# An eight-core transformer block: the identity matmuls in TensorE's planned waits of the rotary half are left out

### Which function is being tuned?

```python
x = x + _L0_attn_a_ref(_layernorm(x), wq, wk_down, wv_down, wk_up, wv_up, wo)
x = x + _L0_ffn_ref(_layernorm(x), w_gate, w_up, w_down)
x = x + _L0_attn_b_ref(_layernorm(x), Wq, bq, Wk, bk, Wv, bv, Wo, bo)   # the rotary half from here
x = x + _L0_ffn_ref(_layernorm(x), w_gate, w_up, w_down)

def _L0_ffn_ref(x, w_gate, w_up, w_down):
    gate, y = fp4_linear(x, w_gate), fp4_linear(x, w_up)
    return fp4_linear(silu(gate) * y, w_down)
```

### What does the change do?

The plan of the rotary half no longer notes any extra matmuls, so line 1611 issues none. The plan's order, its buffers and all other instructions stay. The latent half keeps its own.

```diff
     p.finish = p.run(banks, ("values",))
     for n, bank in enumerate(banks):
         p.open_at[("scores", *bank)] = p.done[("exp", *banks[n - SCORE_BANKS])] + 230 if n >= SCORE_BANKS else p.opened(("scores", *bank))
-    p.keep_warm(WARM)
     return p
```

### What does the profiler show before the change?

How to read it: one execution, slowest core, us unless ns; L and a number is a source line. 1 busy time by engine, 2 the same in 40 slices (tenths; PEclk the granted TensorE clock), 3 DMA queues, 4 the chain that set the end, 5 groups by cost and what they waited for, 6 DMA issues and landing times.

```text
span 743.7 us, 13368 instructions; the slowest of 8 cores (738.0 to 743.7 us)
## 1 busy us (share of the span) xinstructions
PE 710.0 (95%) x4182; PEld 403.4 (54%) x4182; DVE 555.0 (75%) x1356; ACT 372.9 (50%) x783; POOL 297.7 (40%) x347
## 2 busy tenths in 40 slices
PE   8899999999999999999899999999999999999997
PEld 4454555554445445453677887787553333354554
DVE  2366689999999998830389999997679999832543
ACT  3423434623555656687144446555265217697711
POOL 5221036714776876978433444544220000002120
PEclk9999999999999999999999999999999999999999
DMA  8551061030000000000130000000100000000000
GB/s 235 128 128 23 18 186 34 17 87 16 1 1 2 16 2 2 16 2 15 27 56 4 1 1 1 1 1 1 30 1 1 2 16 1 1 18 23 2 28 8
DMA packets 22302, 21.50 MB, mean 29 GB/s; under 512 B 8634, under 2 KB 16828, under 8 KB 22204
## 3 DMA queue, kind: packets, MB, share of 16 engines
q1 hardware_dynamic: 20988, 18.28, 9.9%
q0 software_dynamic: 768, 1.57, 0.9%
q10 hardware_dynamic: 480, 0.79, 0.5%
HBM read 11.29 MB, written 0.62 MB: 16 GB/s over the span
## 4 chain that ended last, share of the span: by engine, by line
PE 26%; DVE 12%; issue 7%; ACT 3%; POOL 2%; POOLq 0%; ACTq 0%; DVEq 0%
PE rotary_ps_out L1732 4%; PE rotary_ps_slot L1771 3%; PE rotary_ps_scores L1714 3%; PE rotary_ps_slot L1688 3%; PE rotary_ps_scores L1771 3%; PE rotary_ps_slot L1788 3%; DVE rotary_ps_slot L2067 2%; DVE rotary_piece_max L2065 2%; ACT rotary_probs L1822 2%; DVE rotary_h_work L2134 1%; PE rotary_ps_scores L1788 1%; PE rotary_ps_slot L1751 1%; DVE rotary_h_source L2153 1%; PE rotary_ps_slot L1780 1%; PE rotary_ps_slot L1747 1%
## 5 line engine op out<-in xcount | busy, mean ns | idle before, releaser
L1210 ACT ACTIVATE latent_probs<-latent_ps_scores 128x512 f32<-128x512 f32 (+1 forms) x320 | 148.6, 540 | 121.0 <-PE latent_ps_scores L1070 70.7
L1295 POOL TENSOR_TENSOR latent_both<-latent_probs 128x512 f32<-128x512 f32 (+2 forms) x144 | 157.9, 1117 | 65.4 <-ACT latent_probs L1210 64.6
L1355 DVE TENSOR_REDUCE latent_piece_max<-latent_ps_slot 128x1 f32<-128x512 f32 x192 | 119.5, 680 | 9.1 <-PE latent_ps_slot L1024 8.8
L1024 PE MATMUL latent_ps_slot<-latent_k_stack,latent_q_stack 96*128 96x512 f32 (+3 forms) x320 | 117.2, 414 | 2.6 <-issue 1.0
L1070 PE MATMUL latent_ps_scores<-latent_q_stack,latent_k_stack 98*128 98x512 f32 (+1 forms) x320 | 109.2, 397 | 1.1 <-ACT latent_probs L1210 0.8
L1822 ACT ACTIVATE rotary_probs<-rotary_ps_scores 128x512 f32<-128x512 f32 (+3 forms) x160 | 72.1, 550 | 51.2 <-PE rotary_ps_scores L1714 41.2
L1024 PEld LDWEIGHTS latent_ps_slot<-latent_k_stack,latent_q_stack 96*128 96x128 f32 x320 | 56.2, 189 | 49.3 <-DVE latent_piece_max L1355 20.5
L1070 PEld LDWEIGHTS latent_ps_scores<-latent_q_stack,latent_k_stack 98*128 98x128 f32 x320 | 59.6, 191 | 30.5 <-ACT latent_probs L1210 17.7
L1359 DVE CUSTOM_DVE_ANT_0 latent_ps_slot<-latent_ps_slot,future_q 128x128 f32<-128x128 f32 (+3 forms) x128 | 59.5, 514 | 18.7 <-PE latent_ps_slot L1024 18.6
L1094 PE MATMUL latent_ps_out<-latent_probs,latent_v_tiles 128*32 128x512 f32 (+3 forms) x640 | 66.7, 534 | 0.6 <-ACT latent_probs L1210 0.6
L2005 POOL TENSOR_TENSOR rotary_quantized<-rotary_h_work,rotary_h_scale 128x704 f32<-128x704 f32 x20 | 29.0, 1450 | 87.9 <-DVE rotary_h_work L2134 82.1
(11 more groups left out here) (254 smaller groups left out, 1206.7 us busy)
## 6 DMA issues: line engine op xcount, KB each, us to landing
latent_q_stack<-w_gate_up_T_high SPq DMA_DIRECT2D x28, 128.0 KB, 2.4
x_tok<-in_x SPq DMA_DIRECT2D x4, 512.0 KB, 10.5
latent_q_stack<-w_gate_up_T_low SPq DMA_DIRECT2D x14, 128.0 KB, 2.4
latent_inverse_all<-latent_inverse SPq DMA_DIRECT2D x28, 64.0 KB, 2.0
latent_k_stack<-latent_k_part POOLq DMA_DIRECT2D x24, 64.0 KB, 2.0
raw_gu<-in_w_gu SPq DMA_DIRECT2D x1, 1408.0 KB, 8.8
latent_probs<-in_wqT_a SPq DMA_DIRECT2D x1, 1024.0 KB, 9.9
latent_probs<-in_wo_a SPq DMA_DIRECT2D x1, 1024.0 KB, 10.5
```

The costliest lines, as they stand in the source:

```text
L1024: nc.tensor.matmul(out[:, 0:w], stacks.q[0:MROW, u % att.ring, row * P:(row + 1) * P], stacks.k[0:MROW, g % att.kv_groups, c * CH:c * CH + ...
L1210: nc.scalar.activation(probs[:, s % att.probs_slots, bank, off:], ps_s[number % SCORE_BANKS][:, off:], ACT.Exp, scale=att.scale).then_inc( ...
L1295: nc.gpsimd.tensor_tensor(both[:, a % SUM_BUFFERS, bank, off:], probs[:, 2 * pair % att.probs_slots, bank, off:], probs[:, (2 * pair + 1) ...
L1355: nc.vector.reduce_max(piece_max[:, u, row, c:c + 1], scored, AX_X).then_inc(slot_read, 1)
```

### How long did it take before?

| what | before |
|---|---|
| time, median of 3 runs | 744.56 us (744.38 to 761.76) |
| the profiled execution's own time | 745.5 us |
| span of the slowest core, and of all eight | 743.7 us; 738.0 to 743.7 us |
| busy: TensorE (PE) | 710.0 us, 95% |
| busy: VectorE (DVE) | 555.0 us, 75% |
| busy: ScalarE (ACT) | 372.9 us, 50% |
| busy: GpSimd (POOL) | 297.7 us, 40% |
| identity matmuls into the slot buffers (L1611) | 142, mean 382 ns, 39.1 us |
| matmuls of the rotary pieces (L1688) | 160, mean 385 ns, 55.3 us |
| VectorE's reads of the pieces, plain and masked (L2065, L2067) | 96, mean 676 ns; 64, mean 720 ns |
| mean granted TensorE clock of the slowest core | 0.989 |

### What happened to the run time?

Change in run time: +1.8%.

| | before | after |
|---|---|---|
| times, us | 744.38, 744.56, 749.22 | 758.07, 759.83 |
| ratio to before, 95% interval | | 1.018 (1.0122 to 1.0239) |
| profiled execution: time | 745.5 us | 759.83 us |
| spans of the eight cores | 738.0 to 743.7 us | 752.9 to 758.0 us |
| granted TensorE clock, by core | 0.988 to 0.995 | 0.944 to 0.952 |

The kernel became about 1.8% slower.

What follows compares the result with a forecast made beforehand. VectorE was taken to pace the piece stretches, a VectorE, ScalarE and GpSimd chain the tail, with TensorE at half clock in both; 8 us (tail) plus 4 (pieces) less 1 made 11 us slower: 756 us, range 749 to 763.

Steps and rivals of the forecast that it cites:

- Removing them shortens the chain almost nowhere: Whole kernel: the identity matmuls stand in TensorE's waits, so removing them gives back perhaps 1 us.
- The 1 us that was taken off for it: After 372 us, where TensorE itself was short of time: perhaps 1 us comes back, subtracted from the forecast cost.
- The tail, 8 us: Last tiles: projection, gate and up products, last down product at low clock cost 2 + 2.7 + 2.3, transposes 1 us.
- The piece stretches, 4 us: Where VectorE reads pieces: three returns to dense scores at the low clock, a part hidden, cost 4 us.
- the slow pieces cost nothing while VectorE reads them: Piece stretches: a piece at half speed, from 385 ns, still fits under its VectorE read of 676 to 720 ns.
- each return to dense work: Behind the pieces: each return to dense scores begins at the low clock for about 3.4 us, costing 1.7 us.
- The rival, that the time ends no slower because the pieces and transposes hold the clock by themselves: Tail too keeps its clock, and 15 identity matmuls between 372 and 391 us come back: 741 us; no separate chance.

### Why the prediction came out where it did

The main cause of the slowdown is TensorE's clock. The identity matmuls stood in waits and cost nothing there; without them the granted clock fell to 0.50, its level of 1.2 GHz, in and behind the three stretches of pieces and in the waits of the tail, and the matmuls that lie on the chain took up to twice as long: the last down product 5.46 us against 2.83 us, a query projection 3.57 us against 1.92 us. With only the tail's matmuls left in, 8.7 us are lost in the piece stretches (in which VectorE reads what TensorE makes and sets the pace) and 1.5 us in the tail (the last tiles, a chain through several engines); with only the pieces' left in, nothing is lost in the piece stretches and 7.8 us in the tail.

The forecast was 756 us, 1.5% slower; it came to 758.07 and 759.83 us, 1.8%. The time is nearer to the forecast than the parts are: the stretches lose 16.9 us in sum (medians of the cores) where 11 were forecast, and the slowest core's span grew by no more than 14.3 us, since the slowest core of before had lost time to falls of the clock of its own. That much is luck. Point by point:

- **Removing them shortens the chain almost nowhere: right.** In the stretches from 300 to 531 us, where 25 went, no time came back (the medians differ by 1.2 us and less, through falls of the clock that single cores have in both kernels: from 300 to 410 us the cores without one took 109.9 to 110.3 us before and 110.2 to 110.3 us after). The 1 us that was taken off for it was not there.
- **The tail, 8 us: close to the median of 8.5 us, and right in the parts that it names.** Forecast were 2 + 2.7 + 2.3 us for the projection, the gate and up products and the last down product, and 1 us for the transposes between them; measured on the slowest core were 1.7 + 2.5 + 2.6 us, and 0.6 us for each of two groups of transposes. Missed was a down product of an earlier tile, which had not been on the chain: VectorE's program has its add ahead of the next tile's rounding, so on four of the eight cores its delay of 1.8 us went into the chain. Those four lost 9.7 to 9.9 us in the tail, the other four 7.2 to 7.3 us.
- **The piece stretches, 4 us: half of what was measured, 8.4 us. This is the step that failed.** It was right that the slow pieces cost nothing while VectorE reads them: VectorE was busy 4.00 us of 4.00 at a clock of 0.50. But the sum allowed each return to dense work 3.4 us at the low clock, or 1.7 us, and only the second cost that much. In the first stretch the clock was at 0.50 from 533.9 us for 13.7 us, of which 8.5 us (539.02 to 547.5 us) were transposes and the projection of a chunk, with TensorE busy in nearly all of it; that cost 4.1 us. In the third it stayed for 23.9 us, nearly 5 us of them in scores and a projection, which cost 2.3 us. The 3.4 us had been read from another fall of the clock, near 361 us, and did not carry over. With nine identity matmuls put back between the first unit's pieces, the clock was 1.00 in the first stretch and all 4.1 us came back, which shows that the loss is the clock's and not the projection's own.
- **The rival, that the time ends no slower because the pieces and transposes hold the clock by themselves: refuted**, as the clock fell to 0.50 in the piece stretches and in the tail on all eight cores.

The Trainium skill's page "TensorE: Matmul & The Clock Gate" says in its Part 1, under "What's actually happening", that the low clock is the default and that activity releases it, with a state at 1.2 GHz and one at 2.4 GHz. The trace agrees as far as it goes: on the cores whose rows stand here every fall is to 0.50, and the windows with 0.61 or 0.73 are mixtures of 0.50 and 1.00. In its section "HAM oscillation — how this bites in real kernels" the same page of the Trainium skill describes a kernel in which each block of matmuls is followed by a wait and the next begins slow; the tail here is that case, with 5.46 us for 2.83 us. In the piece stretches the clock fell without such a wait: in the 4.00 us ahead of the fall at 534 us TensorE was busy for 2.70 us, and its longest idle stretch was 0.89 us.

What is not settled: why the clock stayed low for 8.5 us of dense work in one place (transposes, pieces and a projection) and came back within the 6.6 us of gate and up products in another. The two differ in the kinds of their matmuls, and nothing run here separates these.

### What carries over to other kernels?

Where an engine waits and its work stands on the chain as soon as it resumes, what it does in the wait is not free to leave out: price each block behind a wait, or behind a stretch in which TensorE has little to do, at the low clock for as long as it lasts, and not for a fixed short time. That is an upper bound: here one block of 8.5 us ran at it to its end, another came back to full speed within 6.6 us. Look for such blocks also where another engine sets the pace and TensorE looks busy; nine matmuls of about 0.22 us put there were worth 4.1 us. And check what an engine's program has ahead of the chain's next step: a slower job that was off the chain can come onto it through such a neighbour.

### What did the runs show that was not expected?

The same thin stretch does not always bring the clock down. Between 358 and 364 us, where core 6 of before had come to 0.50 with TensorE busy 0.85 us of 2, core 4 of after kept 1.00 with less:

```profile
358.00:360.00 2.00, 0.62 (x24) 0.35 (x16) 0.00 (x0) 1.08 (x2) 0.00 (x0) 1.00 0.00 0
360.00:362.00 2.00, 1.66 (x8) 1.48 (x9) 0.46 (x2) 0.00 (x0) 1.84 (x6) 1.00 0.02 2
362.00:364.00 2.00, 2.00 (x11) 1.77 (x10) 1.63 (x5) 0.00 (x0) 1.82 (x3) 1.00 0.03 2
```

In the same execution of before, with the same instructions, the clock of four cores fell there and that of four did not. The two slowest cores, 743.6 and 743.7 us, are among the four that fell, the fastest, 738.0 us, is not: such chance falls have a part in which core is the slowest. In the piece stretches and the tail without identity matmuls, all eight cores fell, in every kernel that left them out.
